# Node tiles of 125 nodes with runs of 5 nodes, and expert-weight sums taken early by ScalarE

**Profiler page.** How to read it: one execution, slowest core, us unless ns; L and a number is a source line. 1 busy time by engine, 2 the same in 40 slices (tenths; PEclk the granted TensorE clock), 3 DMA queues, 4 the chain that set the end, 5 groups by cost and what they waited for, 6 DMA issues and landing times.

```text
span 556.1 us, 12450 instructions
## 1 busy us (share of the span) xinstructions
PE 390.3 (70%) x3866; PEld 328.8 (59%) x3866; DVE 413.2 (74%) x928; ACT 247.0 (44%) x627; POOL 173.1 (31%) x213
## 2 busy tenths in 40 slices
PE   2254999457899999999999655440049999999200
PEld 1153877345799999999988544440037777777100
DVE  3999966699799999999557888669954555455196
ACT  0791079348455555555300222471036676767100
POOL 4135036540000000000000105776707788555300
PEclk9999589756799999999999655555559999999755
DMA  6301000047776765746690301222537668775396
GB/s 205 101 22 31 1 1 0 11 102 166 119 162 93 151 122 95 146 96 144 119 302 3 96 1 67 107 99 84 183 58 121 135 144 152 146 137 101 121 392 215
DMA packets 141510, 63.26 MB, mean 114 GB/s; under 512 B 122426, under 2 KB 134400, under 8 KB 141324
## 3 DMA queue, kind: packets, MB, share of 16 engines
q1 hardware_dynamic: 131660, 48.33, 38.4%
q0 software_dynamic: 5760, 14.14, 8.0%
q10 hardware_dynamic: 4032, 0.03, 0.7%
HBM read 16.99 MB, written 18.76 MB: 64 GB/s over the span
## 4 chain that ended last, share of the span: by engine, by line
PE 56%; DVE 23%; DMA 6%; issue 6%; ACT 4%; POOL 2%; SPq 2%; POOLq 0%; ACTq 0%; DVEq 0%
PE bank L1379 25%; PE bank L1492 8%; PE bank L1504 7%; PE bank L1397 5%; PE bank L1365 4%; DMA arena<-arena 3%; PE bank L1333 3%; DVE X L1288 2%; DVE X L1290 2%; DVE second L894 2%; DVE emax L1156 2%; PE bank L1355 1%; POOL dispatched_rows L676 1%; PE bank L1437 1%; ACT arena L750 1%
## 5 line engine op out<-in xcount | busy, mean ns | idle before, releaser
L1379 PE MATMUL bank<-arena 128*128 128x256 f16 x1250 | 150.2, 274 | 1.5 <-DMA arena<-arena 1.5
L1379 PEld LDWEIGHTS bank<-arena 128*128 128x128 f16 x1250 | 118.7, 98 | 15.0 <-issue 1.8
L750 ACT ACTIVATE arena<-bank 128x400 f16<-128x400 f32 x200 | 88.3, 507 | 82.4 <-PE bank L1397 75.8
L1492 PE MATMUL bank<-arena 128*128 128x128 f16 x672 | 62.3, 230 | 27.2 <-DMA arena<-dispatched_rows 24.5
L1043 DVE SCALAR_TENSOR_TENSOR X<-bank,rsdown,X 128x256 f32<-128x256 f32 x125 | 58.1, 481 | 31.1 <-PE bank L1379 31.1
L1492 PEld LDWEIGHTS bank<-arena 128*128 x672 | 49.6, 100 | 40.0 <-issue 29.6
L685 POOL DMA_INDIRECT expert_rows<-arena x56 | 56.9, 1016 | 44.7 <-DVE arena L1269 33.7
L1397 PE MATMUL bank<-second,arena 128*128 128x100 f16 x800 | 58.0, 224 | 16.4 <-DVE second L1034 12.7
L1260 DVE SCALAR_TENSOR_TENSOR arena<-arena 128x256 f16<-128x256 f32 x56 | 27.7, 494 | 48.5 <-ACT arena L821 45.1
L676 POOL DMA_INDIRECT dispatched_rows<-arena x50 | 49.8, 995 | 43.9 <-DVE arena L1143 27.4
L1397 PEld LDWEIGHTS bank<-second,arena 128*128 128x128 f16 x800 | 50.2, 106 | 21.6 <-ACT arena L750 10.5
(11 more groups left out here) (275 smaller groups left out, 514.9 us busy)
## 6 DMA issues: line engine op xcount, KB each, us to landing
arena<-expert_rows SPq DMA_DIRECT2D x5, 1280.0 KB, 12.2
second<-in_L_ffn_w SPq DMA_DIRECT2D x16, 256.0 KB, 4.0
X<-in_x SPq DMA_DIRECT2D x4, 768.0 KB
out<-X SPq DMA_DIRECT2D x4, 640.0 KB
dispatched_rows<-arena SPq DMA_DIRECT2D x9, 130.0 KB
arena<-in_L_ffn_b SPq DMA_DIRECT2D x1, 1024.0 KB, 5.4
arena<-dispatched_rows SPq DMA_TRANSPOSE x56, 3.1
expert_rows<-arena POOLq DMA_INDIRECT x56, 3.1
```

The costliest lines, as they stand in the source:

```text
L750: act.activation(CNT[:, t % 2, :].rearrange("p (a d) -> p a d", a=NT)[:, :, g * SD:(g + 1) * SD], bank[g % CB][:, 0:NT * SD].rearrange("p ...
L1379: last = mm(half_slot(n), AT[:, d % (2 * BT), c * BT + q, :], H[:, s, d, :], start=(j == 0 and s == 0), stop=(j == BT - 1 and s == 1))
L1492: last = mm(bank[j % HB][:, f * P:(f + 1) * P], wparts[:, bass.ds(expert[j], 1), 0, sw, k * D + f * P:k * D + (f + 1) * P].rearrange("p e ...
```

**Old kernel.**

| What | Before |
|---|---|
| Time, median of 3 | 557.83 us |
| The profiled execution | 558.0 us, its span 556.1 us |
| Mean granted TensorE clock | 0.818 |
| PE busy | 390.3 us (70%) |
| DVE busy | 413.2 us (74%) |
| ACT busy | 247.0 us (44%) |
| POOL busy | 173.1 us (31%) |
| From 150 to 270 us, in each 20 us | PE busy 20.0, DVE 17.8 to 17.9, ACT 10.3 to 10.8 |
| From 20 to 40 us | DVE busy 19.28, ACT 19.93, DMA 22 GB/s |
| From 310 to 330 us | PE busy 11.56 at clock 0.50, DVE 18.41 |
| From 520 us to the end | DVE busy 22.11 of 36, DMA 271 GB/s |

**Reference program.**

```python
def _L0_gnn_ref(x, W, edge_index):            # x is the layer-normed input
    loops = jnp.arange(N)
    src = jnp.concatenate([edge_index[0], loops])
    dst = jnp.concatenate([edge_index[1], loops])
    deg = segment_sum(ones, src, N)
    vals = rsqrt(deg)[src] * rsqrt(deg)[dst]
    h = x @ W.T
    return segment_sum(vals[:, None] * h[dst], src, N)

def _moe(tokens, router_w, w1, b1, w2, b2):   # 8 experts, the best 2
    probs = softmax(tokens @ router_w.T)
    rw, re = top_k(probs, 2)
    rw = rw / max(rw.sum(-1), 1e-12)
    combine = zeros.at[arange, re].set(rw)
    out = tokens
    for e in range(8):
        h = gelu(tokens @ w1[e] + b1[e])
        out = out + combine[:, e:e+1] * (h @ w2[e] + b2[e])
    return out

x = x + _L0_gnn_ref(_layernorm(x), L0_gnn_W, stack([src, dst]))
x = x + _moe(_layernorm(x), ...)
```

**Change tried.** A node tile holds 125 nodes instead of 128, so that 25 tiles hold the 3125 nodes exactly and the last three partitions of each tile are padding. A run is 5 nodes, 25 runs to a tile and 625 in all; the eight sets of a tile hold 4, 3, 3, 3, 3, 3, 3 and 3 runs. The packed edge value has the source renumbered to the padded numbering, by three DVE operations. The padding is masked in every chunk of the routing, and loads of x, of the expert rows and stores of the output are cut into 112 and 13 partitions. The expert weights are loaded a second time, early, into the space of the transposed counts; ACT sums their absolute values there, and those sums stand in for the largest values.

```diff
-    GROUP = 4
-    GPT = P // GROUP
+    TN = N // NT
+    CUT = TN // 16 * 16
+    GROUP = 5
+    GPT = TN // GROUP
...
+    KEYS = COLS + COLS % 2
+    PER125 = 4195
+    SETS = (4, 3, 3, 3, 3, 3, 3, 3)
...
+    STEP = (sum(SETS[:SPS]), sum(SETS[SPS:]))
# sync engine
-            for a in range(0, FULL, 6):
-                sp.dma_start(X[:, a:a + 6, :],
-                             x[a * P:(a + 6) * P, :].rearrange("(t p) c -> p t c", p=P)).then_inc(s_x, 16)
...
+            for a in range(0, NT, BT):
+                part = rows_of(x[a * TN:(a + BT) * TN, :])
+                sp.dma_start(X[0:CUT, a:a + BT, :], part[0:CUT]).then_inc(s_x, 16)
+                sp.dma_start(X[CUT:TN, a:a + BT, :], part[CUT:TN]).then_inc(s_x, 16)
+            sp.wait_ge(s_const, CONSTS)
+            sp.dma_start(X[TN:P, :, :].rearrange("p t (a c) -> p (t a) c", c=P // 2),
+                         zerosh[TN:P, :].bitcast(F32).unsqueeze(1).to_broadcast([P - TN, NT * D // (P // 2), P // 2])).then_inc(s_x, 16)
...
+            for o, dram in enumerate((w1, w2)):
+                for e in range(NE):
+                    sp.dma_start(wpass[:, e, o, :].rearrange("p (k c) -> p k c", k=KD),
+                                 dram[e, :, :].rearrange("(k p) c -> p k c", p=P)).then_inc(s_wpass, 16)
...
-                sp.dma_start(yplanes[:, c * BT:(c + 1) * BT, :, :], planes[:, c * BT:(c + 1) * BT, :, :]).then_inc(s_planes[c], 16)
+                at = slice(c * BT, (c + 1) * BT)
+                sp.dma_start(yplanes[0:CUT, at, :, :], planes[0:CUT, at, :, :]).then_inc(s_planes[c], 16)
+                sp.dma_start(yplanes[CUT:TN, at, :, :], planes[CUT:TN, at, :, :]).then_inc(s_planes[c], 16)
# scalar engine, after the row sums and squares of x
+            act.wait_ge(s_wpass, 16 * 2 * NE)
+            for o in range(2):
+                for x in range(NE):
+                    act.activation(wpass[:, x, o, :], wpass[:, x, o, :], ACT.Abs,
+                                   accum_out=emax[:, 0, o * NE + x:o * NE + x + 1]).then_inc(s_emax, 1)
# vector engine
             link(dve.tensor_copy(fsrc[:], esrc[:]))
+            link(dve.tensor_scalar(esrc[:], fsrc[:], float(PER125), None, ALU.mult))
+            link(dve.tensor_scalar(esrc[:], esrc[:], 19, None, ALU.arith_shift_right))
+            link(dve.scalar_tensor_tensor(fsrc[:], esrc[:], float(P - TN), fsrc[:], ALU.mult, ALU.add))
...
-                    win = bass.ds(t * GPT + s * STEP, STEP)
+                    win = bass.ds(t * GPT + s * STEP[0], STEP[s])
...
-                if c == NB - 1:
-                    link(dve.tensor_scalar(picked[:, BT - 1, :], picked[:, BT - 1, :], live[:], None, ALU.mult))
+                link(dve.tensor_scalar(picked[:], picked[:], live[:], None, ALU.mult))
...
-                if c == NB - 1:
-                    link(dve.tensor_scalar(ranks[:, BT - 1, :], ranks[:, BT - 1, :], dead[:], None, ALU.add))
+                link(dve.tensor_scalar(ranks[:], ranks[:], dead[:], None, ALU.add))
...
-            def largest_weights():
-                dve.wait_ge(s_ew, 16 * 2 * NE)
-                for o in range(2):
-                    last = dve.tensor_reduce(emax[:, 0, o * NE:(o + 1) * NE], wf[:, :, o, :], AXX, ALU.max,
-                                             apply_absolute_value=True)
-                last.then_inc(s_emax, 1)
...
             normalise_chunk(1)
-            largest_weights()
             weight_powers()
# tensor engine
-                        for w in range(SETW):
-                            last = mm(bank[g % CB][:, 0:NT * SD].rearrange("p (a d) -> p a d", a=NT)[:, :, w * GROUP:(w + 1) * GROUP],
-                                      hotlow[:, g // SPS, g % SPS * SETW + w, :], hotkey[:, g // SPS, g % SPS * SETW + w, :],
+                        s, first = g // SPS, sum(SETS[g // SPS * SPS:g])
+                        for w in range(SETS[g]):
+                            last = mm(bank[g % CB][:, 0:NT * GROUP * SETS[g]].rearrange("p (a d) -> p a d", a=NT)[:, :, w * GROUP:(w + 1) * GROUP],
+                                      hotlow[:, s, first + w, :], hotkey[:, s, first + w, 0:COLS],
                                       start=True, stop=True)
...
+            pe.wait_ge(s_emax, 2 * NE)
+            mm(bank[6][0:2 * NE, 0:P], emax[:, 0, :], identf[:], start=True, stop=True).then_inc(s_erow, 1)
             turn_rows(0)
             route(0)
             turn_rows(1)
-            pe.wait_ge(s_emax, 1)
-            mm(bank[6][0:2 * NE, 0:P], emax[:, 0, :], identf[:], start=True, stop=True).then_inc(s_erow, 1)
```

More of the change, by code:

```diff
@@ L33, in gnn_moe @@
     NP = NT * P
-    FULL = N // P
-    TAIL = N - FULL * P
-    GROUP = 4
-    GPT = P // GROUP
+    TN = N // NT
+    CUT = TN // 16 * 16
+    GROUP = 5
+    GPT = TN // GROUP
     NG = NT * GPT
@@ L41, in gnn_moe @@
     COLS = GROUP * NT
[L42 to L47, removed]
+    KEYS = COLS + COLS % 2
+    PER125 = 4195
+    assert all(s * PER125 >> 19 == s // TN for s in range(NP)) and NP * PER125 < 1 << 24
+    SETS = (4, 3, 3, 3, 3, 3, 3, 3)
+    SPT = len(SETS)
+    STEPS = 2
+    SPS = SPT // STEPS
+    STEP = (sum(SETS[:SPS]), sum(SETS[SPS:]))
+    STEPW = max(STEP)
     NS = NT * SPT
@@ L63, in gnn_moe @@
     EPS = 1e-5
-    CONSTS = 14
-    assert NT % BT == 0 and NB % 2 == 1 and EP >= E and KD == 2 and NT * P == NP
+    CONSTS = 16
+    assert NT % BT == 0 and NB % 2 == 1 and EP >= E and KD == 2 and TN * NT == N and GPT * GROUP == TN == 125 and sum(SETS) == GPT
     ctx = ExitStack()
@@ L117, in gnn_moe @@
         o += 2 * NT * P
-        hotlow = arena[:, o:o + STEPS * STEP * P].rearrange("p (s w c) -> p s w c", s=STEPS, w=STEP)
-        o += STEPS * STEP * P
+        hotlow = arena[:, o:o + STEPS * STEPW * P].rearrange("p (s w c) -> p s w c", s=STEPS, w=STEPW)
+        o += STEPS * STEPW * P
         assert o <= ARENA and P * NCH <= ARENA
@@ L195, in gnn_moe @@
         wf = second[:, 0:2 * NE * 2 * KD * D].bitcast(F32).rearrange("p (e o w) -> p e o w", e=NE, o=2)
+        wpass = arena[:, 0:2 * NE * 2 * KD * D].bitcast(F32).rearrange("p (e o w) -> p e o w", e=NE, o=2)
         assert NE * 2 * KD * D * 4 <= SECOND
         hself = late(P, [5, D], F32)
-        hotkey = late(P, [STEPS, STEP, COLS], F16)
+        hotkey = late(P, [STEPS, STEPW, KEYS], F16)
         winI = late(P, [NG], I32)
@@ L272, in gnn_moe @@
         gbase = sb("gbase", [P, NG], F32)
-        keytab = sb("keytab", [P, NT, GROUP], F16)
+        keytab = sb("keytab", [P, KEYS], F16)
         iotaf = sb("iotaf", [P, P], F32)
@@ L365, in gnn_moe @@
         s_ew = sem("expert_weights_loaded")
-        s_emax = sem("largest_expert_weights_ready")
+        s_emax = sem("expert_weight_sums_ready")
+        s_wpass = sem("expert_weights_loaded_early")
         s_erow = sem("largest_expert_weights_in_psum")
@@ L413, in gnn_moe @@
         LO = (range(0), range(0), range(0, 3), range(3, 6), range(6, 10))
-        ZEROS = NE + 1 + -(-2 * (NP - N) // P)
+        ZEROS = NE + 1
         EXPO = float(127 + 15 + 126 - (D.bit_length() - 1))
@@ L468, in _ @@
             rest = E - whole * EQ * P
-            sp.wait_ge(s_pad, 3)
+            sp.wait_ge(s_pad, 2)
             for ten, dram in ((edst, dst), (esrc, src)):
@@ L478, in _ @@
             sp.dma_start(b1s, b1).then_inc(s_w, 16)
-            for a in range(0, FULL, 6):
-                sp.dma_start(X[:, a:a + 6, :],
-                             x[a * P:(a + 6) * P, :].rearrange("(t p) c -> p t c", p=P)).then_inc(s_x, 16)
-            cut = TAIL // 16 * 16
-            sp.dma_start(X[0:cut, FULL, :], x[FULL * P:FULL * P + cut, :]).then_inc(s_x, 16)
-            sp.dma_start(X[cut:TAIL, FULL, :], x[FULL * P + cut:N, :]).then_inc(s_x, 16)
+            rows_of = lambda a: a.rearrange("(t p) c -> p t c", p=TN)
+            for a in range(0, NT, BT):
[5 more added lines that the diff above has]
+                         zerosh[TN:P, :].bitcast(F32).unsqueeze(1).to_broadcast([P - TN, NT * D // (P // 2), P // 2])).then_inc(s_x, 16)
             sp.wait_ge(s_val, 1)
@@ L515, in _ @@
             sp.dma_start(xs[NE * REG:NE * REG + P, :], zrow[:]).then_inc(s_zero, 16)
-            for a in range(2 * N, 2 * NP, P):
-                n = min(P, 2 * NP - a)
-                sp.dma_start(ybuf[a:a + n, :], zrow[0:n, 0:D].bitcast(F32)).then_inc(s_zero, 16)
             sp.wait_ge(s_tail, 1)
@@ L550, in _ @@
             for c in range(NB):
-                sp.dma_start(yplanes[:, c * BT:(c + 1) * BT, :, :], planes[:, c * BT:(c + 1) * BT, :, :]).then_inc(s_planes[c], 16)
+                at = slice(c * BT, (c + 1) * BT)
+                sp.dma_start(yplanes[0:CUT, at, :, :], planes[0:CUT, at, :, :]).then_inc(s_planes[c], 16)
+                sp.dma_start(yplanes[CUT:TN, at, :, :], planes[CUT:TN, at, :, :]).then_inc(s_planes[c], 16)
             for c in range(NB):
                 sp.wait_ge(s_fin, (c + 1) * BT)
-                n = BT if c < NB - 1 else BT - 1
                 t = c * BT
```

(36 more changed lines are left out.)

**Effect.** The edit cost 0.92% of the run time.

The changed kernel takes 562.08 us (median of 6 runs, 561.4 to 567.23) against 557.86 us (557.57 to 558.36) for the kernel before. By these medians it is slower by 4.2 us, where 14 us less were forecast. The ratio taken over all runs is 1.0092, with a 95% interval of 1.0056 to 1.0127, which is 5.1 us. The profiled execution has a span of 560.6 us against 556.1.

The account below looks back on a forecast made before the run. The prediction took DVE to bound the prelude and the largest-weights piece, and PE the aggregation. Its terms, -4 - 1.5 - 1 - 1.4 - 8.5 + 1.5, made about -15 us; with 1 us given back it forecast 544 us, 538 to 551.

Parts of the forecast that it names:

- Count matmuls: In the aggregation, 25 matmuls of 125 columns replace 32 of 100: about 0.06 us less a tile, 1 us over 19 tiles.
- the limit of the stage: In the aggregation PE is busy 20 of 20 us, so DVE's 13% less one-hot work buys little.
- The prelude: DVE is the chain at the start; fewer runs gain about 4 us, window keys and fewer transposes about 1.5 us.
- 1 us for the early expert weights: Given back because the early 4 MB share the DMA engines with the prelude's gathers.
- Its way to the other side: 13-partition pieces run on few DMA engines: 39 us in place of DVE's 22, about 561 us; slower overall had 0.05.
- DVE's 8.67 us of reductions: DVE's work for the largest weights and the 0.62 us matmul behind it leave the chain; 8.5 us expected back.
- The eight masking operations: Eight more linked operations of 0.21 us in the routing cost 1.5 us.
- The filling of the pipeline: Before the aggregation, the 6.36 us of transposes stay; some 1.4 us of one-hots and copies go.
- ACT's sums: 16 sums, about 10 us, fall where ACT idles after its row sums and end before the root is wanted.

**Why the prediction was wrong.**

The main cause: 125 nodes to a tile and 5 to a run spoiled two layouts, and what that cost ate up what the smaller work gave. Count matmuls that write PSUM in pieces of 5 words cost 6.4 us, and loads that no longer span the 128 partitions cost 8.1 us (3.7 for x with its zero fill, 4.4 for the expert rows), each figure known to about 2.5 us. With the counts written in one piece and both loads made whole, the kernel took 0.9822 of the time of the kernel before, where the changed kernel took 1.0092: 15.1 us between them. Its 549.2 us lie inside the 538 to 551 that were forecast.

- **Count matmuls, the first step that failed.** The prediction priced them by columns: 25 x 125 against 32 x 100, hence 0.06 us less a tile (at the 0.45 ns a column of its own row, 75 columns less are 0.03). TensorE was rightly named as the limit of the stage, and so DVE's smaller work bought nothing there. But the price per column did not hold: 69 ns for 125 columns against 45 ns for 100, and the tile step grew from 6.90 to 7.19 us, 0.29 us on each of about 19 tiles, 5.5 us. With the same operands and an output in one piece the matmul took 57 ns, the step 6.87 us, 0.03 less than before as the columns would have it, and the kernel 6.4 us less. A set's runs are interleaved in PSUM, so each matmul wrote pieces of 5 fp32 words, where it had written pieces of 4. The Trainium skill (Advanced Engine Details and Errata, PSUM Cachelines) speaks of lines of two fp32 words and says that "every two consecutive elements should be contiguous for best throughput". A piece of 5 leaves a word without a partner, a piece of 4 need not, and the times agree with that, though no run separated the length of the pieces from where they begin. The times do not agree with the same section's sentence that any non-contiguous pattern slows matmuls significantly: pieces of 4 ran at 45 ns for 100 columns, 0.45 ns a column, as the 125 columns in one piece did (57 ns, 0.46 a column).

- **The prelude, the second step that failed.** The prediction gave it about 5.5 us, as the chain before was DVE's own work, and that work did shrink about as priced. It got 0.5 us. x, now loaded in pieces of 112 and 13 partitions (at 250 GB/s, where a whole load ran at 353) with a zero fill behind, arrived 6.6 us later (ACT's first pass over it at 25.2 us against 18.6). The edge table's store stood behind it on the queue and landed at 25.3 us, and the gather of the table rows, at 39.7 us, became what DVE waited for. With x loaded over 128 partitions ACT began at 18.7 us, the gather was off the chain, and the stage began at 108.8 us instead of 112.4, 4.0 us earlier than in the kernel before. The prediction allowed 1 us for the early expert weights; they were loaded in that run too, so by themselves they are not what cost the prelude.

- **The end, where the prediction saw the danger and misjudged it.** Its way to the other side was that the pieces of 13 partitions run on few DMA engines, for 17 us and a total of 561 us. The total came out near that by luck: the end was 3.8 us longer, not 17. The engines were busy all the time, at 245 GB/s in place of 362, and a packet of 2 KB took a median of 124 ns in place of 84. With the expert rows read whole, the kernel took 4.4 us less. Pieces of 112 and 16 partitions were as slow as 112 and 13 (36.9 us for the last stretch against 37.0), whole transfers in ten DMAs as fast as in five (33.3 us against 33.4). The Trainium skill (SBUF — State Buffer, Door 1: The DMA port swizzle) says that a DMA's bandwidth depends on how many of the 16 ports of SBUF its partitions reach; by its table a small piece behind partition 112 reaches 4, but partitions 0 to 111 reach all 16, so that rule does not by itself tell why the pieces of 112 were slow too. The Trainium skill (DMA: Bandwidth & Descriptors, The descriptor swizzle) adds that in a transfer of 128 partitions each engine writes one port. No run here shows which engine wrote which port, so that the cut slows the loads is shown, and why it does stays open.

- **The routing, where a term was mis-sized.** DVE's 8.67 us of reductions and the matmul behind them left the chain, and 8.5 us were expected back. It was 6.5: the reductions had hidden TensorE's transposes and logits and a table load of ACT, which now are the chain. The eight masking operations were priced at 1.5 us, though eight at the 0.21 us it names are 1.7; on the chain they took 0.26 us each and about 2.2 us with their gaps, and the routing from the first chunk to the last position took 2.8 us longer (58.9 to 61.8 us). Net 3.7 us in place of 7. No run took the routing apart, so where the other 0.6 us went is not shown.

- **What held.** The filling of the pipeline lost 1.2 us (29.3 to 28.1 us from the first key one-hots to the first aggregate), against 1.4 forecast. ACT's sums ran in time that it had free: they took 12.8 us instead of about 10, and nothing on the chain waits for them.

**What to carry to other kernels.**

When a size changes, price the layouts with it, not only the counts: a matmul's time may hang on how its output lies in PSUM, and pieces of 5 fp32 words were dear where pieces of 4 were almost free. Keep loads into SBUF over all 128 partitions, even if some lanes then carry rows that nobody reads; a cut into 112 and 16 keeps the engines busy and is still slow. Only cuts at partition 112 were tried, and stores cut there were not slow. And before counting on work that leaves the chain, look for what ran beside it, as that is what the chain will be next.

**What the hardware showed that was not expected.**

- A 125-column f16 matmul, with its weights loaded anew each time, took 69 ns when it wrote 25 pieces of 5 fp32 words and 57 ns when it wrote 125 words in a row.
- In 16 us of the last stretch, loads of 2 KB rows from DRAM over 128 partitions moved 354 to 370 GB/s and those cut at partition 112 moved 245 to 263 GB/s, with the engines' busy share at 0.95 to 1.07 in all of them. A packet of 2 KB took a median of 84 ns in the first and 116 to 124 ns in the second. Stores cut at partition 112 moved 367 GB/s.
- A queue with much ahead of it held up the engine that issues DMAs: the edge table's issue took 5.32 us behind the cut loads of x, and 0.35 us with x loaded whole. At the end one issue took up to 4.30 us with cut loads and 4.04 us with whole ones, so the cut is not needed for it.
